# Moving four pieces of a kernel's prologue: router operands, one tile's split, V's low parts, adapter loads

**Trace summary.** One profiled execution on the slowest core, in us unless ns is written; L12 is line 12 of the kernel. 1 busy time (PEld: TensorE's weight loads), 2 busy tenths in 40 slices (PEclk: granted clock), 3 DMA queues, 4 the chain that ended last, 5 costly groups with the idle time before them and its releaser, 6 DMA issues.

```text
span 1516.9 us, 28751 instructions
## 1 busy us (share of the span) xinstructions
PE 1450.1 (96%) x7300; PEld 906.5 (60%) x7300; DVE 964.6 (64%) x2744; ACT 882.6 (58%) x1841; POOL 693.6 (46%) x539
## 2 busy tenths in 40 slices
PE   6897999977899999999999999999999999999997
PEld 3676777653465555566665555566665555565664
DVE  5664888897466666666666666665666666666663
ACT  4576666554565555655665565655665555655652
POOL 4664666565444444444444444444444444444440
PEclk9999999988899999999999999999999999999999
DMA  9686555330233333333333333333223333333322
GB/s 312 203 293 218 185 184 185 104 93 16 85 93 94 107 94 93 92 107 97 103 101 94 93 92 100 102 97 92 92 92 93 107 94 93 93 102 103 108 63 76
DMA packets 160951, 176.14 MB, mean 116 GB/s; under 512 B 104851, under 2 KB 123238, under 8 KB 160785
## 3 DMA queue, kind: packets, MB, share of 16 engines
q1 hardware_dynamic: 156118, 161.56, 34.3%
q10 hardware_dynamic: 4795, 14.15, 2.7%
HBM read 135.97 MB, written 39.32 MB: 116 GB/s over the span
## 4 chain that ended last, share of the span: by engine, by line
PE 78%; POOL 7%; issue 6%; DVE 5%; ACT 1%; DMA 1%; SPq 0%; ACTq 0%; POOLq 0%; DVEq 0%
PE pair L86 20%; PE pair L88 19%; PE pair L87 19%; PE pair L1674 7%; POOL v_lo L256 7%; PE pair L1663 6%; PE pair L1505 2%; PE pair L1544 1%; PE pair L1543 1%; PE pair L1550 1%; DVE m_lo L1734 1%; PE pair L1524 1%; PE pair L472 1%; DMA fourier<-in_fourier 1%; PE pair L1511 0%
## 5 line engine op out<-in xcount | busy, mean ns | idle before, releaser
L1373 POOL TENSOR_TENSOR t_narrow<-t_a_raw,t_narrow 128x256 f16<-128x256 f32 x64 | 42.9, 671 | 574.6 <-ACT x_hi L1187 574.6
L86 PE MATMUL pair<-m_hi,s_hi 128*128 128x512 f16 x512 | 195.6, 382 | 7.8 <-DVE t_u L1955 5.4
L256 POOL TENSOR_TENSOR v_lo<-v_x,v_hi 128x1024 fp32r<-128x1024 f32 x64 | 154.6, 2420 | 98.4 <-ACT v_hi L250 98.3
L87 PE MATMUL pair<-m_lo,s_hi 128*128 128x512 f16 x512 | 194.6, 380 | 0.0
L88 PE MATMUL pair<-m_hi,s_lo 128*128 128x512 f16 x512 | 194.6, 380 | 0.0
L1396 POOL TENSOR_TENSOR s_lo<-t_xt,s_hi 128x512 f16<-128x512 f32 x128 | 145.4, 1166 | 60.7 <-ACT s_hi L1193 60.7
L86 PE MATMUL pair<-t_narrow,x_hi 128*128 128x352 f16 x512 | 161.3, 315 | 1.1 <-DVE t_narrow L1791 1.1
L87 PE MATMUL pair<-t_narrow,x_hi 128*128 128x352 f16 x512 | 161.2, 315 | 0.0
L88 PE MATMUL pair<-t_narrow,x_lo 128*128 128x352 f16 x512 | 161.0, 314 | 0.0
L1375 POOL TENSOR_TENSOR x_lo<-t_xt,x_hi 128x512 f16<-128x512 f32 x128 | 152.0, 1207 | 0.0
L86 PE MATMUL pair<-m_hi,x_hi 128*128 128x512 f16 x384 | 147.6, 384 | 0.3 <-DVE u L1914 0.3
(11 more groups left out here) (291 smaller groups left out, 3714.3 us busy)
## 6 DMA issues: line engine op xcount, KB each, us to landing
v_x<-in_x SPq DMA_DIRECT2D x64, 512.0 KB, 3.4
t_xt<-in_x_t SPq DMA_DIRECT2D x64, 512.0 KB, 3.2
out<-t_out_sb SPq DMA_DIRECT2D x64, 512.0 KB, 2.7
rhs_b<-bk_hi SPq DMA_DIRECT2D x256, 64.0 KB, 2.3
t_a_raw<-in_lora_a SPq DMA_DIRECT2D x128, 64.0 KB, 2.8
t_bd<-w_kinds SPq DMA_DIRECT2D x128, 64.0 KB, 2.3
t_rhs_c<-bk_lo SPq DMA_DIRECT2D x128, 64.0 KB, 2.3
blk_raw<-in_left_blocks ACTq DMA_DIRECT2D x10, 512.0 KB, 4.7
```

Source lines behind the costliest of these rows:

```text
L86: pe.matmul(out, a_hi, b_hi, start=start, stop=False, skip_group_check=skip)
L87: pe.matmul(out, a_hi, b_lo, start=False, stop=False, skip_group_check=skip)
L256: pool.tensor_tensor(v["v_lo"][:, s, :], v["v_x"][:, slot, :], f(v["v_hi"][:, s, :]), ALU.subtract).then_inc(v["v_lo_ready"], 1)
```

**Starting point.**

| | us |
|---|---|
| median of three runs | 1517.94 (1517.74 to 1518.43) |
| the profiled execution, and its span | 1518.98, 1516.9 |
| TensorE busy over the span | 1450.1 (96%) |
| VectorE, ScalarE, GpSimd busy | 964.6, 882.6, 693.6 |
| 313 to 331 us: TensorE busy, granted clock | 13.84 of 18, 0.77 |
| 340 to 358 us | 12.54 of 18, 0.78 |
| 358 to 366 us | 7.62 of 8, 0.63 |
| 366 to 385 us | 15.98 of 19, 1.00 |
| 385 to 400 us | 8.34 of 15, 0.59 |
| 418 to 436 us (a step of the loop) | 18.00 of 18, 1.00 |

**Computes.**

```python
# L0: x [128, 64, 1024]; every sample picks one of 16 64x64 matrices and one of 32 rank-16 adapters
h     = einsum('bct,bcd->bdt', x, L0_cond_weights[cond])
query = h @ Wq.T
rk    = aux_keys @ Wr.T
router_scores = einsum('bsr,nr->bsn', query @ Wr.T, rk) / sqrt(48) + log_rel
top_idx = top_k(router_scores, 8)
w       = softmax(einsum('bsd,bskd->bsk', query, aux_keys[top_idx]) / 8 + log_rel[top_idx])
aux_out = einsum('bsk,bskh->bsh', w, aux_values[top_idx]) @ Wvd.T @ Wvu.T
log_var = log1p(var(h)); norm_var = log_var / (mean(log_var) + 1e-6)    # mean over all rows
u    = clip(norm_var * 0.5 + sigmoid(gelu(h @ Wu1.T + bu1) @ Wu2.T + bu2) * 2.5, 0, 5)
gate = sigmoid(gate_w1 * clip((u - 0.5) / 1.5, 0, 1) + gate_bias); gate = where(gate < 0.05, 0, gate)
x = x + h + gate * aux_out
# L1: base linear with a per-sample adapter, then a linear whose update goes through a Fourier matrix
y = x @ base_weight.T + base_bias + (x @ A[id].T) @ B[id].T
x = x + y @ W_base.T + b_base + 0.5 * irfft_update(y)
```

**Modification.** Router operands: their six VectorE operations move from ahead of step 0's `pa_lo` to behind its query and z. Tile 2's split on ScalarE moves from behind `p1` to directly behind step 1's narrow eviction. V's evicted high part (`rhs_a`) moves from the end of ScalarE's step 2 to behind its tanh, and V's low parts from the end of VectorE's step 2 to step 3, behind u's split. The adapter loads go ahead of those of tiles 4 and 5 and no longer wait for V's low parts, but for all units of `m_low`. `m_low` units 5, 6 and 7, the one placement of `const_placed`, and two memsets also take other places on VectorE.

```diff
--- before.py
+++ after.py
@@ -1112,13 +1112,13 @@
             sp.wait_ge(s["mixq_done"], q - 1)
             load_conditions(q, q)
             load_wa(q, q % 2)
-        load_x(4, 0)
-        load_x(5, 1)
-        sp.wait_ge(s["vb_ready"], 1)
+        sp.wait_ge(s["m16_lo_ready"], len(UNITS))
         sp.wait_ge(s["const_cleared"], 1)
         sp.wait_ge(f_["bk_stored"], 32 * LBLK)
         load_adapters(0, 0)
         load_adapters(1, 1)
+        load_x(4, 0)
+        load_x(5, 1)
 
         def step(n, q):
             p = q % 2
@@ -1257,7 +1257,9 @@
             if isinstance(n, int) and n == 0:
                 m_high(4)
                 m_high(5)
-            if p == 1 and (not isinstance(n, int) or 1 < n < NT - 2):
+            if isinstance(n, int) and n == 1:
+                act.wait_ge(s["wa_stored"], 16)
+            if p == 1 and (not isinstance(n, int) or n + 2 < NT):
                 split_x(n + 1, (q + 1) % 4)
             if p == 0 and (not isinstance(n, int) or 2 < n < NT):
                 sums_high(n, q)
@@ -1276,8 +1278,6 @@
                 act.wait_ge(s["prod_done"], n * 4 - 3)
                 act.copy(p1[:], pm_ps[:, LEFT]).then_inc(s["p1_ready"], 2)
             if isinstance(n, int) and n == 1:
-                act.wait_ge(s["wa_stored"], 16)
-                split_x(2, 2)
                 m_high(8)
             if isinstance(n, int) and n == 2:
                 m_high(12)
@@ -1286,6 +1286,10 @@
                 act.wait_ge(s["arg_ready"], n + 1)
                 act.activation(b["th"][:], b["arg"][:], ACT.Tanh, scale=TANH_C
                                ).then_inc(s["tanh_ready"], 1)
+            if isinstance(n, int) and n == 2:
+                act.wait_ge(s["m16_lo_ready"], len(UNITS))
+                act.wait_ge(s["v_mm_ready"], 2)
+                act.copy(b["rhs_a"][:], out_ps[:]).then_inc(s["va_ready"], 1)
             if p == 1 and (not isinstance(n, int) or n + 2 < NT):
                 split_x(n + 2, (q + 2) % 4)
             if has_new(n):
@@ -1337,9 +1341,6 @@
                 m_high(11)
             if isinstance(n, int) and n == 2:
                 sums_high(2, 2)
-                act.wait_ge(s["m16_lo_ready"], len(UNITS))
-                act.wait_ge(s["v_mm_ready"], 2)
-                act.copy(b["rhs_a"][:], out_ps[:]).then_inc(s["va_ready"], 1)
 
         steps(act, step)
 
@@ -1773,14 +1774,13 @@
         m_low(0)
         m_low(1)
         a_low(2)
+        dve.memset(f(b["q_b"][BOT:P, :]), 1.0)
+        dve.memset(f(b["lhs_c"][:]), 1.0)
         a_low(3)
 
         dve.wait_ge(s["router_in"], 48)
         link(dve.tensor_copy(logrel_hi, logrel))
         dve.tensor_tensor(logrel_lo, logrel, f(logrel_hi), ALU.subtract).then_inc(s["router_split"], 1)
-        dve.wait_ge(s["const_hi_ready"], 1)
-        dve.tensor_tensor(b["rhs_c"][BOT:BOT + 1, 0, :], pm_ps[BOT:BOT + 1, :], f(b["rhs_c"][BOT:BOT + 1, 0, :]),
-                          ALU.subtract).then_inc(s["const_placed"], 1)
         dve.wait_ge(s["router_mm_done"], 1)
         dve.tensor_copy(wtw, score_ps[0:BOT, 0:2 * BOT]).then_inc(s["wtw_ready"], 1)
         dve.wait_ge(s["wu_hi_ready"], 1)
@@ -1791,22 +1791,27 @@
             last = dve.scalar_tensor_tensor(wq_groups(half, 1), wq_raw(half), HQ_SCALE, wq_groups(half, 0),
                                             ALU.mult, ALU.subtract)
         last.then_inc(s["wu_split"], 1)
+        dve.wait_ge(s["const_hi_ready"], 1)
+        dve.tensor_tensor(b["rhs_c"][BOT:BOT + 1, 0, :], pm_ps[BOT:BOT + 1, :], f(b["rhs_c"][BOT:BOT + 1, 0, :]),
+                          ALU.subtract).then_inc(s["const_placed"], 1)
         link(dve.reciprocal(b["lv_d"][:], b["lv_d"][:]))
         dve.wait_ge(s["ln_ready"], 1)
         link(dve.tensor_tensor(b["lv_num"][:], b["lv_ln"][:], b["lv_is1"][:], ALU.add))
         link(dve.tensor_tensor(b["lv_num"][:], b["lv_num"][:], b["lv_d"][:], ALU.mult))
         link(dve.tensor_tensor(b["lv_log"][:], b["lv_num"][:], var, ALU.mult))
         dve.tensor_reduce(b["mean"][:, 0:1], b["lv_log"][:], AX.X, ALU.add).then_inc(s["lsum1_ready"], 1)
-        dve.wait_ge(s["router_mm_done"], 2)
-        dve.tensor_scalar(router[0][:], score_ps[:, 2 * BOT:2 * BOT + NSLOT], float(RDIM) ** -0.5, None, ALU.mult)
-        link(dve.tensor_scalar(router[1][:], keys, float(BOT) ** -0.5, None, ALU.mult))
-        halves = [slice(h * NSLOT, (h + 1) * NSLOT) for h in range(2)]
-        dve.tensor_copy(b["router_a"][:, halves[0]], router[0][:])
-        link(dve.tensor_copy(b["router_a"][:, halves[1]], router[1][:]))
-        for h in range(2):
-            last = dve.tensor_tensor(b["router_b"][0:BOT, halves[h]], router[h][0:BOT, :],
-                                     f(b["router_a"][0:BOT, halves[h]]), ALU.subtract)
-        last.then_inc(s["router_split"], 1)
+
+        def router_low():
+            dve.wait_ge(s["router_mm_done"], 2)
+            dve.tensor_scalar(router[0][:], score_ps[:, 2 * BOT:2 * BOT + NSLOT], float(RDIM) ** -0.5, None, ALU.mult)
+            link(dve.tensor_scalar(router[1][:], keys, float(BOT) ** -0.5, None, ALU.mult))
+            halves = [slice(h * NSLOT, (h + 1) * NSLOT) for h in range(2)]
+            dve.tensor_copy(b["router_a"][:, halves[0]], router[0][:])
+            link(dve.tensor_copy(b["router_a"][:, halves[1]], router[1][:]))
+            for h in range(2):
+                last = dve.tensor_tensor(b["router_b"][0:BOT, halves[h]], router[h][0:BOT, :],
+                                         f(b["router_a"][0:BOT, halves[h]]), ALU.subtract)
+            last.then_inc(s["router_split"], 1)
 
         def wa_low():
             dve.wait_ge(s["wa_mm_done"], KC // 2)
@@ -1819,8 +1824,6 @@
             dve.wait_ge(s["row_in"], 48)
             dve.tensor_scalar(b["gates"][:, 3:6], b["gates"][:, 0:3], 0.5, None, ALU.mult
                               ).then_inc(s["gates_ready"], 1)
-            dve.memset(f(b["q_b"][BOT:P, :]), 1.0)
-            dve.memset(f(b["lhs_c"][:]), 1.0)
 
         def v_low(p):
             return dve.tensor_tensor(b["rhs_b"][0:BOT, p, :], out_ps[0:BOT, :], f(b["rhs_a"][0:BOT, :]), ALU.subtract)
@@ -1857,6 +1860,10 @@
             if last_quarter(n, q):
                 dve.wait_ge(s["c_hi_ready"], n * 2 - 2)
                 low_part(n - 3, 0, RIGHT, u2[:]).then_inc(s["c_lo_ready"], 2)
+            if isinstance(n, int) and n == 3:
+                dve.wait_ge(s["va_ready"], 1)
+                v_low(0)
+                v_low(1).then_inc(s["vb_ready"], 1)
             if has_new(n):
                 dve.wait_ge(s["pa_hi_ready"], n + 1)
                 for cols, weights in ((HQ[p], 1), (LORA[p], 2)):
@@ -1867,7 +1874,7 @@
                 wa_low()
                 row_constants()
             if one:
-                m_low(6)
+                m_low(5)
             if isinstance(n, int) and n == 2:
                 m_low(9)
             if has_mid(n):
@@ -1894,11 +1901,12 @@
                 dve.tensor_tensor(b["z"][:], mix_ps[:, 0:NUNC], b["bu1"][:], ALU.add
                                   ).then_inc(s["z_ready"], 1)
             if start:
+                router_low()
                 variance_norm()
                 m_low(2)
                 m_low(3)
             if one:
-                m_low(7)
+                m_low(6)
             if isinstance(n, int) and n == 2:
                 m_low(10)
                 m_low(11)
@@ -1906,6 +1914,8 @@
                 dve.wait_ge(s["z2_ready"], n + 1)
                 dve.scalar_tensor_tensor(b["arg"][:], b["z2"][:], 1.0, b["z"][:], ALU.add, ALU.mult
                                          ).then_inc(s["arg_ready"], 1)
+            if one:
+                m_low(7)
             if second_part(n, q):
                 dve.wait_ge(s["prod_done"], n * 4 - 4)
                 if isinstance(n, int) and n == 2:
@@ -1972,8 +1982,6 @@
                 dve.wait_ge(s["clipped"], n * 2 + 2)
                 dve.tensor_scalar(c1(UNORM), c1(SCALED), 0.0, 1.0, ALU.max, ALU.min
                                   ).then_inc(s["unorm_ready"], 1)
-            if start:
-                m_low(5)
             if first_part(n, q):
                 dve.wait_ge(s["c_hi_ready"], n * 2 - 1)
                 low_part(n - 1, 0, LEFT, pm_ps[:, LEFT]).then_inc(s["sums_done"], 1)
@@ -1992,10 +2000,6 @@
             if second_part(n, q):
                 dve.wait_ge(s["c_hi_ready"], n * 2 - 1)
                 low_part(n - 1, 1, LEFT, u3[:]).then_inc(s["c_lo_ready"], 1)
-            if isinstance(n, int) and n == 2:
-                dve.wait_ge(s["va_ready"], 1)
-                v_low(0)
-                v_low(1).then_inc(s["vb_ready"], 1)
 
         steps(dve, step)
```

**Effect.** The edit hardly moved the run time (-0.28%).

The changed kernel takes 1513.87 us (median of 8 runs, 1511.34 to 1515.87), against 1518.07 us for the kernel before beside it: ratio 0.9972, 95% interval 0.9962 to 0.9982, so 4.2 us faster where 10.5 were forecast, and above the range's upper end of 1513. Timed again on another occasion it took 1513.04 us against 1518.17 (0.9966, 0.9953 to 0.9979), 5.1 us faster; both the median and the trace came as expected for that second occasion.

A forecast was written before the change was run, and what follows sets the result against it. TensorE was taken to bound the kernel, its waits in steps 0 to 3 carried to the end. Terms 0 + 4.8 + 5.7 = 10.5 us off 1517.9 gave about 1507.5 us, range 1501.5 to 1513.

The forecast's parts named there:

- step 0: Router operands moved behind query and z: TensorE's 3.6 us wait reappears two instructions later; 0, between 1 lost and 1.5 won.
- step 1: Tile 2's earlier split starts unit 8 sooner: 3.8 us off the 5.4 us wait for u, about 1 of clock; 4.8 us.
- step 3: u's split ahead of V's low parts, adapters ahead of tiles 4 and 5: net 4.7 us, about 1 of clock; 5.7.
- The clock: In steps 1 and 3, about 1 us each added for TensorE's granted clock; step 1's following stretch ran at 0.63.
- The counter-case: Late router delays step 1 by 3 us or more, tile 2's split delays query's copy, step 3 trades waits; about 1520 us.

**Why the prediction was wrong, point by point.**

The forecast was 10.5 us, as 0 from step 0, 4.8 from step 1 and 5.7 from step 3; measured were 4.2 and 5.1 us (1513.87 against 1518.07, and 1513.04 against 1518.17). The gain is step 3's. Step 1's did not come, as VectorE there ran beside GpSimd's work, which had moved along with it, and the router's new place cost what else could have been won: with the router put back the kernel took 1510.55 us.

**What made the kernel faster: step 3's moves, as forecast; no gain of the others shows in the time.** In step 3, the split of the value output (`t_u_sb`) stood behind V's low parts on VectorE and TensorE waited 3.9 us for it, then 2.7 us for an adapter load issued behind two tiles' loads. With these moves alone, in the kernel before, the time fell from 1517.61 to 1510.97 us. With all the other moves and without these it stayed at 1517.91 against 1518.17 (ratio 0.9998). I had put this term at 5.7 us: 3.9 plus 2.7, less 1.9 for a new wait on V's low parts, plus 1 of clock. The waits went as said. The new one was mis-sized: 3.3 us, not 1.9. Of the 1.4 us more, 0.4 is VectorE's low part ahead of V's, which took 1.19 us where it had taken 0.75; V's two took 2.34 us, as before (2.35), and the rest is not taken apart. The stage from step 2's query product to the first output matmul fell from 28.1 us (in the kernel before and with all moves but step 3's) to 23.05 in the change, and to 24.05 with step 3's moves alone. From there to step 4 it was 20.8 us, or 20.4 with step 3's moves alone, against 21.3 to 21.4 in the kernels without step 3's moves and with a like clock. That is 5.0 to 5.6 us by the traces and 6.6 by the time, so the term as a whole held.

**The step that failed: step 1, 4.8 us forecast, none measured.** With all the moves but step 3's the time did not fall. I took 3.8 us off the wait of 5.4 us for the sum u (`t_u`), as GpSimd would be "through most of its work by then", and 1 us more for the clock. The savings that I named, 1 us of waiting and a reduction of 2.45 us falling to 0.4, come to about 3.1 us, so 0.7 of the 3.8 had no row behind it. And GpSimd was not through. With the early split of tile 2 its sums for block B22 moved too, over VectorE's penalty and unit 8's low part, and tile 3's split followed at once over the gelu. The penalty grew from 0.29 to 1.46 us and unit 8 from 1.86 to 2.71; the reduction fell to 1.26 only. From the top 8 to u it took 7.8 us, where it had taken 8.5: 0.8 saved.

What came ahead of the top 8 cost more than that. Units 5, 6 and 7 now all stand ahead of it in step 1, and the last two, with the tanh's argument (`t_arg`) between them, run beside GpSimd's split of tile 2: they took 1.66, 1.38 and 2.18 us, where the kernel before had a unit in 1.27 us and the argument in 0.42. So VectorE reached the top 8 8.6 us behind the query product (7.4 and 7.8 us in two variants with the same order in step 1). With the old order it took 6.4 us where TensorE was at its upper clock in between, and 8.7 in the trace of before, where it was not. So the wait was 5.9 us, and the stage from query product to u took 17.05 us (15.96 and 16.36 in those two variants), against 15.72 and 15.74 in the two traces with the old order and the upper clock. Moving B22's sums away from this chain, with all else kept, cut the wait to 3.3 us and the penalty and unit 8 back to 0.29 and 1.27 us, which shows the cause for what comes behind the top 8. That the rest is the three units ahead of it is read from the traces alone; no run put them back. The Trainium skill, GPSIMD Engine Reference, section 1, Specifications, says that GpSimd shares its SBUF interfaces with VectorE and contends with instructions that have two SBUF inputs or run in a 2-port mode. The trace agrees: the low part of a unit, with two SBUF inputs, takes 1.27 us alone and 2.71 beside GpSimd's sums here, while the sum u of step 1, with one input in PSUM, takes 0.68 us in every trace, beside GpSimd too. The penalty has one SBUF input and was stretched as well; in which mode it ran no trace shows.

**The router: right against the kernel before, and a cost that I had not seen.** I said that the wait for step 0's low part would only move to the mean's matmul, which needs the router's bank read out, for a net of 0 (between 1 us lost and 1.5 won). Against the kernel before that is so: step 1's query product came 0.7 to 0.8 us later, and the router's move alone left the time at 1517.74 against 1518.17. But within the change it takes back what the other moves of step 0 would have won. With the router put back, and all else kept, the kernel took 1510.55 us instead of 1513.04 to 1513.87, and step 1's query product came 3.3 to 3.5 us sooner; at step 4 it was 3.7 to 3.9. The intervals of the timed ratios just touch (0.9926 to 0.9965, against 0.9953 to 0.9979 and 0.9962 to 0.9982), so it is the traces that carry this. Between step 0's narrow product and the mean's matmul TensorE waited once there, for 2.0 us, and kept its upper clock (1.00 from 313 to 331 us); in the change it waited 1.2 and 3.7 us and was at the lower one for part of that stretch (0.79). The 32 matmuls of the value operand behind that took 4.0 us in the one and 7.3 us in the other.

**The clock: in step 1 I counted as a gain what was luck.** I added about 1 us twice, from stretches of the kernel before with a granted clock of 0.63 (step 1) and 0.59 (step 3). The trace that I read them from had 0.84 over 300 to 420 us. Two kernels that are no faster, with the router's move alone and with all moves but step 3's, had 0.89 there, as the change has. From 361 to 369 us, the end of step 1's stage, these two had 0.91 and 1.00 and the change 0.79 and 0.85: no clock was won there. Step 3's 1 us is open. From 387 to 402 us the two had 0.77 and the change 0.89, and the waits explain only 3.9 of the 5.0 us that its stage lost against the kernel with all moves but step 3's. But two variants with step 3's moves had 0.77 there too. The Trainium skill, TensorE: Matmul & The Clock Gate, in Part 1 (The HAM clock gate), says that the number of slow matmuls varies from run to run of one kernel. The traces agree: two executions with the same instructions up to step 2 differ by 2.2 us at the sum u of step 1, with a clock of 0.63 and 1.00 between the query product and the top 8.

**What was lost outside the stage.** In its first trace the changed kernel gains 7.3 us between a GpSimd memset at 287 to 290 us, ahead of everything that changed, and step 4, yet its span is only 3.3 us shorter. It is 2.5 us later already at that memset, and 1.5 us longer from step 4 to the end. The early part varies from 287.45 to 290.03 us over the nine traces of the two kernels and their variants: 288.80 and more in the changed kernel and its three closest variants, 287.95 and less in the other four, with the same instructions. The clock of the first 60 us does not explain it (0.94 in the change and 0.97 before, but 1.00 in the trace with 290.03 us). The late part took 1098.33 us twice and 1099.7 to 1100.0 in the other seven, also in a kernel without step 3's moves. In those seven the last output's first matmuls ran slow (a granted clock of 0.89 to 0.93 from 1480 us on, against 1.00 in the two). What decides either isn't settled, and no run was made on it.

**The counter-case.** It had step 1 held back by 3 us or more and 1520 us. Against the kernel before, the hold-back was 0.8 us at most at step 1, and step 3 outweighed it. But against the same kernel with the router put back it was 3.3 to 3.5 us, so the counter-case had this mechanism and its size right; it came as a gain lost and not as a time above the kernel before.

Not settled: whether the moves of steps 0 and 1, on top of step 3's, cost anything. The medians say 2.1 to 2.9 us, the traces 1.3 to 1.4 at step 4 and another 1.3 to 2.2 ahead of the first memset, where nothing was changed, and the intervals (0.9933 to 0.9967 with step 3's moves alone, and 0.9953 to 0.9979) overlap. Nor is it settled whether step 1's moves pay once the router is put back: that kernel took 1510.55 us and step 3's moves alone 1510.97, while its trace is 2.4 us sooner at step 4.

**What to carry to other kernels.**

When a piece moves earlier on one engine, follow what it releases on the other engines, and see what that will then run beside. Here a wait of VectorE for ScalarE of 1.03 us went, but the penalty, unit 8, the gelu and its reduction still took 6.3 us together (6.0 before), as GpSimd's work had moved along with them; with B22's sums elsewhere they took 3.7. Price a wait by what TensorE does behind it as well: in eight traces with waits of 3.6 to 5.3 us in all TensorE then ran the next 32 matmuls at the lower clock, 3.3 us longer, and in the one with 2.0 us it did not. Read a stage from an event just ahead of the change, and from more than one trace, before any clock gain is counted; what one trace has at the lower clock is not yet the change's to win.

**What the runs showed of the hardware that was not expected.**

- A tensor-scalar operation on 128x256 fp32 took 0.29 us, and 1.46 beside GpSimd's sums; a gelu step took 0.42 us alone and 2.56 us beside GpSimd's sums, in the kernel with the router put back.
- Cutting the 5.9 us wait in step 1 to 3.9 or 3.3 us left 0 to 0.3 us at step 4, while the kernel with the router put back, whose step 1 began some 3.3 us sooner, kept all of it. With B22's sums late, 1.6 us were given back in a longer wait in step 2, where these sums then ran beside VectorE. The rest was not taken apart; from 387 to 402 us the granted clock was 0.77 in both of those traces (B22's sums late, unit 8's low part late) and 0.89 in the change's.
